# Padding rows of a routed expert buffer: eight rows to a partition, four row numbers per load

**Profiler page.** The page is one execution under the profiler, slowest core; times in us unless marked ns, Lnnn a source line. Parts: engine busy times, 40 slices in busy tenths (PEclk is TensorE's granted clock), DMA queues, the critical chain, the costliest instruction groups (busy, mean ns, idle before and its releaser), DMA issues.

```text
span 398.0 us, 9795 instructions
## 1 busy us (share of the span) xinstructions
PE 310.6 (78%) x2395; PEld 259.8 (65%) x2395; DVE 229.8 (58%) x988; ACT 202.8 (51%) x526; POOL 218.1 (55%) x319
## 2 busy tenths in 40 slices
PE   0899599999999999998999983049878897885000
PEld 0364388888888888887888882039767776774000
DVE  3974337788888888887888765402222222222085
ACT  1253647667766766765766740314444443442063
POOL 5013222576777777676776545204777777777300
PEclk9999759999999999999999997559999999999555
DMA  8859611222222222222222220945777777771297
GB/s 216 255 166 251 263 35 56 80 89 96 91 90 96 99 83 93 99 87 85 99 80 99 99 67 28 157 130 178 218 228 242 228 234 231 229 241 53 81 319 234
DMA packets 52459, 57.74 MB, mean 145 GB/s; under 512 B 7021, under 2 KB 40432, under 8 KB 52433
## 3 DMA queue, kind: packets, MB, share of 16 engines
q1 hardware_dynamic: 45040, 48.02, 39.2%
q0 software_dynamic: 4544, 8.44, 6.6%
q10 hardware_dynamic: 2848, 0.99, 1.4%
HBM read 30.56 MB, written 14.97 MB: 114 GB/s over the span
## 4 chain that ended last, share of the span: by engine, by line
PE 55%; DMA 17%; SPq 16%; issue 6%; DVE 2%; POOL 1%; ACT 1%; ACTq 1%; POOLq 0%; DVEq 0%
PE bank L1347 18%; PE bank L1357 15%; DMA xwin<-lines 6%; PE bank L1264 5%; SPq L482 5%; DMA w_blk<-w_all 4%; PE bank L1299 4%; PE bank L1468 3%; SPq L491 3%; SPq L497 3%; PE bank L1287 2%; DMA wide<-result 2%; PE bank L1477 2%; PE bank L1276 2%; DMA fold_sb<-in_fold 2%
## 5 line engine op out<-in xcount | busy, mean ns | idle before, releaser
L657 POOL DMA_INDIRECT result<-y,to x78 | 76.7, 983 | 43.9 <-DVE to L1207 26.5
L1347 PE MATMUL bank<-S,xwin 100*128 100x144 f32 x512 | 80.8, 308 | 1.6 <-DMA xwin<-lines 1.6
L1357 PE MATMUL bank<-filt_sb,samp 128*128 128x128 f32 x576 | 77.8, 285 | 1.1 <-issue 1.0
L596 POOL DMA_INDIRECT routed<-payload,slot x64 | 62.5, 976 | 26.2 <-issue 14.5
L1347 PEld LDWEIGHTS bank<-S,xwin 100*128 100x128 f32 x512 | 69.5, 194 | 11.0 <-issue 9.1
L1357 PEld LDWEIGHTS bank<-filt_sb,samp 128*128 128x128 f32 x576 | 70.9, 196 | 5.6 <-ACT samp L757 3.6
L728 ACT ACTIVATE ysp<-bank 100x512 f32<-100x512 f32 (+1 forms) x96 | 43.3, 486 | 38.3 <-PE bank L1299 38.3
L1215 DVE TENSOR_TENSOR y<-bank,w_blk 128x256 f32<-128x256 f32 x39 | 16.5, 424 | 70.8 <-PE bank L1477 70.7
L1468 PE MATMUL bank<-rowsT,w_blk 128*128 128x256 f32 x156 | 44.2, 407 | 14.9 <-DMA w_blk<-w_all 13.7
L924 DVE TENSOR_TENSOR S<-ysp,bank 100x512 f32<-100x512 f32 (+1 forms) x96 | 52.6, 550 | 2.2 <-ACT ysp L728 1.1
L757 ACT ACTIVATE samp<-bank 128x432 f32<-128x432 f32 (+1 forms) x96 | 47.1, 491 | 10.6 <-PE bank L1347 6.5
(11 more groups left out here) (107 smaller groups left out, 437.3 us busy)
## 6 DMA issues: line engine op xcount, KB each, us to landing
w_blk<-w_all SPq DMA_DIRECT2D x39, 321.0 KB, 2.8
xwin<-lines SPq DMA_DIRECT2D x64, 120.0 KB
xwin<-lines SPq DMA_DIRECT2D x32, 160.0 KB
rows_in<-routed SPq DMA_DIRECT2D x39, 129.0 KB
wide<-result SPq DMA_DIRECT2D x16, 256.0 KB, 4.6
w_all<-in_experts SPq DMA_DIRECT2D x4, 642.0 KB, 7.4
out_tiles<-res SPq DMA_DIRECT2D x8, 256.0 KB, 4.5
wide<-in_x_rows SPq DMA_DIRECT2D x3, 512.0 KB, 9.1
```

The costliest lines, as they stand in the source:

```text
L596: nc.gpsimd.indirect_dma_start(routed, bass.IndirectOffsetOnAxis(slot[:, par, c2:c2 + 1], 0), payload[:, q, c2, :], None).then_inc((s.scat ...
L657: nc.gpsimd.indirect_dma_start(result, bass.IndirectOffsetOnAxis(to[:, slot, j:j + 1].bitcast(U32), 0), y[:, slot, j, :], None, bounds_che ...
L1347: last = nc.tensor.matmul(bank[5 + (par + g) % 2][:, i * TAPS * TT:(i + 1) * TAPS * TT], xwin[:, par, t, :], weights[:, t], start=True, st ...
L1357: last = nc.tensor.matmul(bank[7][:, 0:C], samp[:, par, j, :], filt_sb[:, order[j], :], start=(j == 0), stop=(j == TAPS - 1))
```

**Old kernel.**

| what | value |
| --- | --- |
| time, median of 3 executions (lowest to highest) | 396.54 us (396.08 to 396.97) |
| the profiled execution's own time | 399.82 us |
| its span in the profile | 398.0 us |
| TensorE busy | 310.6 us, 78% of the span |
| VectorE, ScalarE, GpSimd busy | 58%, 51%, 55% |

**Task.**

```python
x = x + deform_conv(layernorm(x))              # (4, 32, 32, 128), 3x3 taps, learned offsets and masks
t = x.reshape(4, 1024, 128)
xf = layernorm(t).reshape(-1, 128)             # 4096 tokens
logits = xf @ gate_w + gate_b                  # 8 experts
top2_vals, top2_idx = top_k(softmax(logits), 2)
cw = zeros((N, 8)).at[arange(N)[:, None], top2_idx].add(top2_vals)
for w1, b1, w2, b2, we in experts:             # 128 -> 256 -> 128
    acc += we[:, None] * (gelu(xf @ w1 + b1) @ w2 + b2)
x = t + acc
```

**Modification.** The table of padding rows lies in 32 partitions with eight consecutive rows (8 x 516 = 4128 bytes) in each, where it lay in 128 partitions with two rows 128 apart in each. Each write of 256 rows is then 32 pieces of 4128 bytes, where it was 256 pieces of 516 bytes; the rows and bytes written are the same. SP and ScalarE each read their four row numbers with one multi-value load and then issue four transfers, where they read a number, issued a transfer, and read the next.

```diff
+PAD_RUN = 8
...
-    padding = np.zeros((P, SUBS, ROW), np.int32)
-    padding[:, :, C] = 2 * P * BANDS + np.arange(SUBS) * P + p[:, None]
+    padding = np.zeros((BLOCK // PAD_RUN, PAD_RUN, ROW), np.int32)
+    padding[:, :, C] = 2 * P * BANDS + np.arange(BLOCK).reshape(-1, PAD_RUN)
...
-        padding_sb = sb("padding_sb", [P, SUBS, ROW], I32)
+        padding_sb = sb("padding_sb", [BLOCK // PAD_RUN, PAD_RUN, ROW], I32)
...
-        def write_padding(eng, e):
-
-            row = eng.value_load(pad_row[0:1, e:e + 1], min_val=e * REGION, max_val=e * REGION + P * BANDS)
-            eng.dma_start(routed[bass.ds(row, BLOCK), :].rearrange("(j p) w -> p j w", p=P),
-                          padding_sb[:, :, :].bitcast(F32)).then_inc(s.pads_written, 16)
+        def write_paddings(eng, kind, first, n):
+
+            _, rows = nc.values_load_multi_w_load_instructions(
+                pad_row[0:1, first:first + n], engines=[kind], min_val=0, max_val=(EXPERTS - 1) * REGION + P * BANDS)
+            for row in rows:
+                eng.dma_start(routed[bass.ds(row, BLOCK), :].rearrange("(p j) w -> p j w", j=PAD_RUN),
+                              padding_sb[:, :, :].bitcast(F32)).then_inc(s.pads_written, 16)
...
-            sp.dma_start(routed[IDLE_ROW:IDLE_ROW + BLOCK, :].rearrange("(j p) w -> p j w", p=P),
+            sp.dma_start(routed[IDLE_ROW:IDLE_ROW + BLOCK, :].rearrange("(p j) w -> p j w", j=PAD_RUN),
...
             sp.wait_ge(s.pad_ready, 1)
-            for e in range(SP_PADS):
-                write_padding(sp, e)
+            write_paddings(sp, mybir.EngineType.SP, 0, SP_PADS)
...
             act.wait_ge(s.pad_ready, 1)
-            for e in range(SP_PADS, EXPERTS):
-                write_padding(act, e)
+            write_paddings(act, mybir.EngineType.Activation, SP_PADS, EXPERTS - SP_PADS)
```

**Estimate beforehand.** Only the padding writes were taken to hold the kernel where the change acts; 1.6 us from the issue plus 3.9 us from the landing gave 5.5 us, so 391.2 us, 8 times in 10 between 389.2 and 394.2.

**Effect.** New time over old: 0.9931, so faster.

The kernel with the change takes 393.51 us (median of 16 runs, 392.39 to 396.63). In the same comparison the kernel before takes 396.89 us (16 runs, 394.87 to 397.89). The ratio is 0.9931, with a 95% interval of 0.9911 to 0.9951. That is 2.7 us saved by the ratio and 3.4 us by the medians: the direction that was forecast and inside the range, but only half to six tenths of the 5.5 us of the sum. The profiled execution took 394.12 us, its span is 392.1 us.

The account below looks back on a forecast made before the run.

Parts of the forecast that it names:

- the 5.5 us of the sum: Padding stage before block 0: 1.6 us from earlier issue plus 3.9 us from shorter landing of the last padding write.
- nothing but the padding writes holds the kernel: Before block 0, TensorE waits for block 0's row load, which waits for the eighth padding write, landing after 6.66 us.
- the pieces and not the 1.03 MB fill the DMA engines: During the padding writes, 2,048 pieces of 516 bytes fill the DMA engines, which move only 129 to 133 GB/s.
- The next wait that was named: Block 0's weights, moving up only with SP's queue to about 253, may take part; they land near 256 to 257.
- the later stages only move up: After the padding stage, the later stages were to start earlier but otherwise stay unchanged.
- the issue: On SP's queue, one load for four (0.9 us) and 0.7 us per write put the last write 1.6 us earlier.
- the landing: Last padding write: an eighth of the pieces at 259 GB/s, so landing falls from 6.66 to about 2.5 to 3 us.
- The way to slower that was named: Padding writes from 32 partitions move at half of 133 GB/s, rows 5 us later, kernel 401 us; slower given 0.06.

**Why the forecast had the direction and missed the size.**

The forecast took 5.5 us off: 1.6 us because one load for four row numbers lets the last padding write go out sooner, and 3.9 us because that write, in fewer and longer pieces, lands sooner (landing is the time from issue to completion). The profiled executions of all eight timings, read in the same way: the first column of numbers is the time from the end of pad_row to the first write's issue (by ScalarE), the second from there to the issue of block 0's row load, the third is the whole stage to TensorE's first transpose of block 0. All in us. Two traces of one and the same kernel differ by 0.84 us in the stage (the change) and 0.23 us (the rows in every fourth partition).

| kernel | to the first write | first write to row load | stage |
| --- | --- | --- | --- |
| before: 256 pieces of 516 bytes, one number at a time | 0.74 | 11.41 | 14.47 |
| single load alone | 1.48 | 11.73 | 15.46 |
| layout alone, one number at a time | 0.76 | 7.44 | 10.44 |
| the change, first trace | 1.49 | 7.39 | 11.12 |
| the change, second trace | 1.60 | 8.16 | 11.96 |
| the change, weights of block 0 after the rows | 1.47 | 7.18 | 11.00 |
| the change, rows in every fourth partition, first trace | 1.48 | 5.82 | 9.54 |
| the same, second trace | 1.49 | 5.92 | 9.77 |

**The main cause.** The kernel is faster because eight writes of 32 pieces of 4128 bytes get through in about 7.4 to 8.2 us from the first issue to the row load, where eight writes of 256 pieces of 516 bytes took 11.4 us, and TensorE was idle for all of it. The new layout does this alone: with it and the old reading of the row numbers the stage fell from 14.47 to 10.44 us and the kernel from 399.54 to 394.69 us. The single load adds nothing to it. The DMA records in the traces show the same without the wait for the first write: from the start of their first piece to the end of their last the eight writes take 8.6 us with the old layout, under either way of reading the numbers, 5.7 to 6.7 us with the new one (four traces), and 3.4 us with the new one in every fourth partition (both traces).

**What held.** It was forecast that nothing but the padding writes holds the kernel in this stage, and that the pieces and not the 1.03 MB fill the DMA engines. The first held in the kernel before and wherever the single load is in; with the layout alone SP's own queue was busy up to the row load, so it was as late as the writes. The second held as far as it goes: the bytes were the same in every run, and the time fell with 32 long pieces for 256 short ones. Whether it is their number, their length or their addresses in HBM was not separated. The next wait that was named, the weights of block 0, did not bite: the first expert matmul, at 257.37, waited last for ScalarE's copy of the transposed rows. That the later stages only move up held to about 1 us: from the first transpose of block 0 to the end of the span it took 135.2 and 135.6 us in the two traces with the old layout and 134.8 to 136.3 us in the six with the new one.

**The first step that failed: the issue.** The forecast took 1.6 us off because with one load for four numbers the last write starts sooner. It did start sooner (3.8 us after pad_row in the first trace of the change, 5.25 us before), although SP took 1.65 us over its four numbers (245.03 to 246.68) and not the 0.9 us of the forecast. But the last landing does not follow the last issue while the DMA engines still have a queue. The first write's issue is what starts that queue, and the single load makes it later, 1.5 to 1.6 us after pad_row instead of 0.75, because all four numbers are read before anything is issued. With the single load alone the last landing grew from 6.66 to 9.17 us, the stage by 1.0 us, and the total did not change (ratio 1.001, 0.9978 to 1.0041). So this term, forecast at +1.6 us, was worth -1.0 us in the stage with the old layout and -0.7 and -1.5 us with the new one, against the two traces of the change. These are differences of single traces. That it gains nothing is shown, by the total too; that it loses is shown only for the first issue, 0.7 to 0.9 us later in all six traces that have it.

**The second step that failed: the landing.** The last write's landing was to fall from 6.66 us to 2.5 to 3 us. It fell to 4.82 us, and to 6.15 us in a second trace. The forecast priced the transfer at 259 GB/s and had it nearly over when the last write was issued. That rate was read in a window of the kernel before, where the pieces came from 128 partitions and where, by the DMA records, 58 of the 259 GB/s were the last scatters of tokens. In the change the windows with most of the writes show 231 and 204 GB/s, of which 33 are scatters. The writes also began only 1.5 us after pad_row, and were not near their end at the last issue. What held them to that rate is where the rows lie. The 32 pieces of each write are in partitions 0 to 31. With the same pieces in partitions 0, 4, 8 and so on to 124 the rate reached 380 GB/s (316 in one window of a second trace), the last write landed in 3.07 us (3.15 us in a second trace), and the stage fell by a further 1.6 and 2.2 us to 9.54 and 9.77 us. Timed side by side the medians were 394.79 us for the change and 393.05 us for the spread rows.

The Trainium skill, page "SBUF — State Buffer", section "Door 1: The DMA port swizzle (why `[64,N]` ≈ `[32,N]`)", says that partitions 0 to 31 reach only 8 of the 16 ports between SBUF and the DMA engines, and gives about 218 GB/s for 8 ports. With that figure the trace agrees: in the two windows with most of the writes 198 and 171 GB/s are the padding writes, the other 33 of the 231 and 204 GB/s being scatters. By the same page's bit rule partitions 0, 4, 8 to 124 reach all 16 ports, and the 380 GB/s, 347 of them padding writes, are well above what it gives for 8. No run here tells this rule from another by which spread partitions are faster.

**The way to slower that was named.** The forecast's strongest rival was that 32 pieces out of 32 partitions draw on fewer paths and move at half of 133 GB/s, so that the kernel takes 401 us. It was the right mechanism with the wrong price. The neighbouring partitions do hold the writes back, but to 60 to 70% of what spread rows reach (231 of 380 GB/s in the first traces, 217 of 316 in the second), not to half of the 133 GB/s of the small pieces. Since large pieces gain more than that, the kernel still came out faster.

**Two terms together.** The forecast's 5.5 us was 1.6 for the issue and 3.9 for the landing. The stage gave 3.35 us. Added up as the forecast did it, the last issue came 1.43 us sooner in the first trace of the change and its landing was 1.84 us shorter, so the landing looks like the only term that failed. But the two are not independent: with the single load alone the last issue also came 1.44 us sooner, and the landing grew by 2.51 us. Told apart by the runs with one edit each, the issue took back 0.7 us and the layout alone gave 14.47 - 10.44 = 4.0 us. That 4.0 us is close to the forecast landing term by luck: in that run SP, which reads a number before each write, had work up to the row load, and the landing did not show on the chain. With the single load the writes themselves end the stage, and there the neighbouring partitions cost 1.6 to 2.2 us. That the total came out inside the range is owed to the range's width, not to the two terms.

**What stays open.** The weights of block 0, which load beside the last writes, were moved behind the row load; the row load then went out 8.65 us instead of 8.88 us after pad_row, so they do not explain the long landing of the first trace. In the second (9.76 us) their pieces ran beside the writes for 1.6 us, and how much of its 6.15 us that cost is open. Spread rows with the old reading of the numbers were not tried. Neither was it tried why the 516-byte pieces from 128 partitions moved at 129 to 133 GB/s while the engines were full, after 259 GB/s in the window before. That the single load makes the total slower beside the new layout is not shown: the change and the layout alone were not timed in one comparison. The nearest pair that was, the layout alone (394.69 us) and the change with the weights of block 0 behind the rows (395.73 us), is too close for 6 and 7 runs to tell apart.

**What to carry to other kernels.**

When several transfers wait for one event and the DMA engines stay busy until the last of them lands, the time is set by the first issue and by the work in the queue; bringing the last issue forward moves waiting from the sequencer into the landing. Reading many addresses at once is then paid at the start. When pieces are merged to have fewer of them, place the remaining ones on partitions spread over all 128 rather than on the first 32 (here every fourth), and read the rate from the windows before and after.

**What the runs showed of the hardware.**

The same 32 pieces per write went from 231 GB/s to 380 GB/s at best when their partitions were every fourth instead of 0 to 31; by the DMA records one piece of 4128 bytes took 271 to 321 ns on average and then 163 to 170 ns (two traces and two queues each), while the engines were about as busy (DMA share 1.04 and 0.99 in the windows with these rates). Pieces of 516 bytes took 28 ns in the first write of the kernel before and 55 to 64 ns on average over all eight writes; why is not shown. A read of a row number on SP took longer from one to the next with the layout alone, 0.50, 0.53, 0.80 and 0.88 us on the chain, but in the kernel before, where the DMA engines were as full, the four reads show 0.61, 0.57, 0.53 and 0.37 us, so what stretches it is open.
